# Hidden-layer output product as two fp16 halves split on GpSimd, and a reordered opening of the following attention stage

## The diff under test

In the second phase the output weights and the hidden values become fp16. ACT scales the turned hidden values by a factor worked out from the largest possible value; POOL casts each quarter to a high half and subtracts it to get a low half; PE multiplies both halves. POOL's finish of a tile is cut in two, with the four splits between its parts. The scale factors take five new small steps on DVE before the first tile. In the third phase each weight has its own load semaphore, the loads are issued in the order key bias, key weights, first rows, query weights, first context, value weights, output weights, and the turning of the weights is woven into the order of the first key, value and query products; ACT alone evicts the turned weights.

```diff
-        w_syn, w_out = sb("w_syn", [P, DC, N], F16), sb("w_out", [P, NC_, D])
+        w_syn, w_out = sb("w_syn", [P, DC, N], F16), sb("w_out", [P, NC_, D], F16)
+        h_hi, h_lo = sb("h_hi", [P, NC_, P], F16), sb("h_lo", [P, NC_, P], F16)
...
-            def finish(t):
+            def finish_first(t):
                 link = linked(pool, xr_a, 2 * t)
                 pool.wait_ge(r_ld, 16 * (t + 1))
                 link(nc.gpsimd.tensor_tensor(xb2[:], x_res[:], bet[:], ALU.add), wait=False)
                 pool.wait_ge(xres_set, t + 1)
                 nc.gpsimd.tensor_tensor(xr[:], xr[:], out_b[:], ALU.add).then_inc(xr_set, 1)
+
+            def finish_rest(t):
                 pool.wait_ge(yn_set, t + 1)
+                link = linked(pool, xr_a, 2 * t + 1)
                 link(nc.gpsimd.tensor_tensor(xr[:], yn[:], gam[:], ALU.mult))
                 pool.wait_ge(y_st, 16 * (t + 1))
                 nc.gpsimd.tensor_tensor(yo[:], xr[:], xb2[:], ALU.add).then_inc(yo_set, 1)
+            def split_hidden(t, n):
+                at = slice(n * 4, (n + 1) * 4)
+                if n == 0 and not (isinstance(t, int) and t == 0):
+                    pool.wait_ge(o_full, t)
+                hold(pool, hT_set, t * ZB + (n + 3), passed)
+                nc.gpsimd.tensor_copy(h_hi[:, at, :], hT[:, at, :]).then_inc(hhi_set, 1)
+                pool.wait_ge(hhi_set, t * ZB + (n + 1))
+                nc.gpsimd.tensor_tensor(h_lo[:, at, :], hT[:, at, :], h_hi[:, at, :], ALU.subtract).then_inc(hlo_set, 1)
+
             def tile(t, k, prev, prev2, more_z, more_ln):
                 if prev2:
-                    finish(t - 2)
+                    finish_first(t - 2)
+                if prev:
+                    for n in range(ZB):
+                        split_hidden(t - 1, n)
+                if prev2:
+                    finish_rest(t - 2)
...
             def evict_hidden(t, n):
                 act.wait_ge(hT_full, t * ZB + (n + 1))
-                nc.scalar.copy(hT[:, n * 4:(n + 1) * 4, :], tb[n % 2][:].rearrange("p (c q) -> p c q", c=4)).then_inc(hT_set, 1)
+                act.wait_ge(hlo_set, t * ZB + (n + 1))
+                nc.scalar.activation(hT[:, n * 4:(n + 1) * 4, :], tb[n % 2][:].rearrange("p (c q) -> p c q", c=4), ACT.Identity,
+                                     scale=h_up[:, 0:1]).then_inc(hT_set, 1)
...
+            nc.vector.tensor_reduce(syn_top[:], syn_b[:], AX.X, ALU.max, apply_absolute_value=True).then_inc(thr_set, 1)
+            nc.vector.tensor_scalar(top_t[:], scale[:, 0:1], float(D), syn_top[:], ALU.mult, ALU.add).then_inc(thr_set, 1)
+            nc.vector.tensor_scalar(top_t[:], top_t[:], 1e-20, 1.0 / TOP, ALU.max, ALU.mult).then_inc(thr_set, 1)
+            nc.vector.reciprocal(h_up[:], top_t[:]).then_inc(scale_set, 1)
+            nc.vector.tensor_scalar(h_down[:], top_t[:], scale[:, 1:2], None, ALU.mult).then_inc(scale_set, 1)
...
             def hidden_out(t):
                 pe.wait_ge(ob_free, t + 1)
                 for n in range(ZB):
-                    pe.wait_ge(hT_set, t * ZB + n + 3)
+                    pe.wait_ge(hlo_set, t * ZB + (n + 5))
                     for c in range(4):
                         m = n * 4 + c
-                        mm = nc.tensor.matmul(ob[:], hT[:, m, :], w_out[:, m, :], start=m == 0, stop=m == NC_ - 1)
+                        for half in (h_hi, h_lo):
+                            mm = nc.tensor.matmul(ob[:], half[:, m, :], w_out[:, m, :], start=m == 0 and half is h_hi,
+                                                  stop=m == NC_ - 1 and half is h_lo)
...
 def order_c(part):
     if part == 0:
-        todo += [("qT", -1), ("q", -1), ("qq", -1)]
-        todo += [("K", -1, 0), ("K", -1, 1), ("V", -1, 0), ("K", -1, 2), ("V", -1, 1)]
+        todo += [("w", 1), ("K", -1, 0), ("K", -1, 1), ("w", 2), ("V", -1, 0), ("K", -1, 2), ("V", -1, 1)]
+        todo += [("w", 0), ("sw", -1), ("qT", -1), ("w", 3), ("q", -1), ("qq", -1)]
...
-            for n, w in enumerate((wq, wk, wv, wo)):
-                sp.dma_start(w_raw[n][:], w.rearrange("(c p) d -> p c d", p=P)).then_inc(w_ld, 16)
+                sp.dma_start(bk_c[:], column(bk, P)).then_inc(b_ld, 16)
+            load_weight(1, wk)
             sp.dma_start(x_in[:, 0, :], x2[0]).then_inc(x_ld[0], 16)
+            load_weight(0, wq)
+            load_context(0, 0)
+            load_weight(2, wv)
+            load_weight(3, wo)
...
             query_ints(0)
+            weight_ints(0, w_raw[0])
+            weight_ints(1, w_raw[3])
+            dve.wait_ge(v_ld, 64)
+            evict_value(0, 0, -1, 0, 0)
+            evict_value(0, 0, -1, 1, 0)
+            row_scales()
             norm_first(1, 1, 0)
             query_row(0, 0, -1, 0)
             evict_query(0, 0, -1, 0)
-            evict_value(0, 0, -1, 0, 0)
-            evict_value(0, 0, -1, 1, 0)
```

More of the change, by code:

```diff
@@ L946, in phase_b @@
     UP = 1024.0
+    TOP = 16384.0
     ZB = N // 512
@@ L965, in phase_b @@
         z_scale = sb("z_scale", [P, 1])
+        syn_top, top_t, h_up, h_down = sb("syn_top", [P, 1]), sb("top_t", [P, 1]), sb("h_up", [P, 1]), sb("h_down", [P, 1])
         x_in, xn = sb("x_in", [P, D]), sb("xn", [P, D])
@@ L999, in phase_b @@
             "t_set", "e_set", "nv_set", "v_set", "u_a", "thr_a", "bad_set", "bad_full", "flag_set"))
-        hid_set, h_set, hT_full, hT_set, o_full, ob_free = (sem(n) for n in ("hid_set", "h_set", "hT_full", "hT_set", "o_full", "ob_free"))
+        hid_set, h_set, hT_full, hT_set, hhi_set, hlo_set, o_full, ob_free = (sem(n) for n in (
+            "hid_set", "h_set", "hT_full", "hT_set", "hhi_set", "hlo_set", "o_full", "ob_free"))
         xr_a, xr_set, xres_set, y_a, ymv_set, ystd_set, yn_set, yo_a, yo_set = (sem(n) for n in (
@@ L1070, in _ @@
             pool.sem_inc(yo_set, 1)
-            def finish(t):
+            pool.sem_inc(hlo_set, 4)
+            def finish_first(t):
                 link = linked(pool, xr_a, 2 * t)
@@ L1082, in finish @@
                 nc.gpsimd.tensor_tensor(yo[:], xr[:], xb2[:], ALU.add).then_inc(yo_set, 1)
+            def split_hidden(t, n):
[6 more added lines that the diff above has]
+                nc.gpsimd.tensor_tensor(h_lo[:, at, :], hT[:, at, :], h_hi[:, at, :], ALU.subtract).then_inc(hlo_set, 1)
             def tile(t, k, prev, prev2, more_z, more_ln):
                 if prev2:
-                    finish(t - 2)
-            tiles(pool, tile)
-            finish(TILES - 2)
-            finish(TILES - 1)
+                    finish_first(t - 2)
[4 more added lines that the diff above has]
+                    finish_rest(t - 2)
+            tiles(pool, tile)
+            finish_first(TILES - 2)
+            for n in range(ZB):
+                split_hidden(TILES - 1, n)
+            finish_rest(TILES - 2)
+            finish_first(TILES - 1)
+            finish_rest(TILES - 1)
         @block.scalar
@@ L1152, in _ @@
             z_root(0)
+            act.wait_ge(scale_set, 6)
             def tile(t, k, prev, prev2, more_z, more_ln):
@@ L1335, in post_first @@
                 dve.wait_ge(xr_set, t + 1)
-                nc.vector.scalar_tensor_tensor(y[:], ob[:], scale[:, 1:2], xr[:], ALU.mult, ALU.add).then_inc(ob_free, 1)
+                nc.vector.scalar_tensor_tensor(y[:], ob[:], h_down[:], xr[:], ALU.mult, ALU.add).then_inc(ob_free, 1)
                 hold(dve, ob_free, t + 2, passed)
@@ L1356, in _ @@
             dve.wait_ge(thr_set, WINDOW + 5)
+            dve.wait_ge(v_ld, 64)
+            nc.vector.tensor_reduce(syn_top[:], syn_b[:], AX.X, ALU.max, apply_absolute_value=True).then_inc(thr_set, 1)
+            dve.wait_ge(thr_set, WINDOW + 6)
+            nc.vector.tensor_scalar(top_t[:], scale[:, 0:1], float(D), syn_top[:], ALU.mult, ALU.add).then_inc(thr_set, 1)
+            dve.wait_ge(thr_set, WINDOW + 7)
+            nc.vector.tensor_scalar(top_t[:], top_t[:], 1e-20, 1.0 / TOP, ALU.max, ALU.mult).then_inc(thr_set, 1)
+            dve.wait_ge(thr_set, WINDOW + 8)
+            nc.vector.reciprocal(h_up[:], top_t[:]).then_inc(scale_set, 1)
+            nc.vector.tensor_scalar(h_down[:], top_t[:], scale[:, 1:2], None, ALU.mult).then_inc(scale_set, 1)
             dve.wait_ge(v_ld, 64)
@@ L1461, in hidden_out @@
                 for n in range(ZB):
-                    pe.wait_ge(hT_set, t * ZB + n + 3)
+                    pe.wait_ge(hlo_set, t * ZB + (n + 5))
                     for c in range(4):
                         m = n * 4 + c
-                        mm = nc.tensor.matmul(ob[:], hT[:, m, :], w_out[:, m, :], start=m == 0, stop=m == NC_ - 1)
+                        for half in (h_hi, h_lo):
+                            mm = nc.tensor.matmul(ob[:], half[:, m, :], w_out[:, m, :], start=m == 0 and half is h_hi,
+                                                  stop=m == NC_ - 1 and half is h_lo)
                 mm.then_inc(o_full, 1)
             def count_bad(t):
+                pe.wait_ge(hT_set, t * ZB + 2)
```

(90 more changed lines are left out.)

## The program it belongs to

```python
def _L0_ffn_ref(x, W_syn, b_syn, W_out, b_out, gamma, beta):       # second stage, 3200 rows of 512
    z = x_flat @ ternary_quant(W_syn).T + b_syn                     # 512 -> 2048, weights -1, 0, +1 times a scale
    topv, _ = jax.lax.top_k(z, k)                                   # k = 204 of 2048
    hidden = jnp.where(z >= topv[:, -1:], jax.nn.relu(z), 0.0)
    out = hidden @ ternary_quant(W_out).T + b_out                   # 2048 -> 512
    return layernorm(x + out, gamma, beta)

def _L1_xattn_ref(x, cond, mask, wq, bq, wk, bk, wv, bv, wo, bo):  # third stage, 32 sequences of 100 rows
    q = _w8a8_linear(x, wq, bq)                                     # rows and weights rounded to 8-bit integers
    k, v = cond @ wk.T + bk, cond @ wv.T + bv                       # 361 context rows
    attn = softmax(q @ k.T / sqrt(d) + mask)                        # 16 heads of 32
    return _w8a8_linear(attn @ v, wo, bo)
```

## Where the time went without the edit

| what | value |
|---|---|
| time, median of 3 runs | 4300.1 us (4295.57 to 4300.18) |
| the profiled execution: time, span | 4301.11 us, 4299.3 us |
| granted TensorE clock, mean share of full speed | 0.979 |
| busy share of the span: PE, DVE, ACT, POOL | 95%, 58%, 44%, 7% |
| 2600 to 2800 us, inside the second phase: PE, DVE, ACT, POOL busy | 200.00, 174.16, 151.87, 41.98 us |
| output product's matmuls (L1465), 800 records | 348.9 us |
| last store of the second phase issued | 2974.68 us |
| first scores of the third phase on PE | 3056.51 us |

### Profiler output for the unedited kernel

One profiled execution on the slowest core, in us unless ns is written; L12 is line 12 of the kernel. 1 busy time (PEld: TensorE's weight loads), 2 busy tenths in 40 slices (PEclk: granted clock), 3 DMA queues, 4 the chain that ended last, 5 costly groups with the idle time before them and its releaser, 6 DMA issues. The chain is left out here.

```text
span 4299.3 us, 62553 instructions
## 1 busy us (share of the span) xinstructions
PE 4074.6 (95%) x19148; PEld 2240.2 (52%) x19148; DVE 2495.8 (58%) x6112; ACT 1872.9 (44%) x4055; POOL 321.2 (7%) x225
## 2 busy tenths in 40 slices
PE   7999999999999999999995899995799999999998
PEld 3555555555555555555553445443455555555554
DVE  3644635526446265363554788885566666666665
ACT  2423424324244243342433777773355445554554
POOL 0000000000000000000001122222300000000000
PEclk9999999999999999999997999997899999999998
DMA  5103122041131310312203010113211011110110
GB/s 145 58 27 96 43 74 63 21 115 36 38 91 36 91 47 31 105 36 64 65 8 113 20 37 29 37 34 105 78 37 34 27 36 35 36 34 27 36 35 10
DMA packets 150608, 224.98 MB, mean 52 GB/s; under 512 B 8522, under 2 KB 77770, under 8 KB 149761
## 3 DMA queue, kind: packets, MB, share of 16 engines
q1 hardware_dynamic: 150401, 222.43, 17.1%
HBM read 178.96 MB, written 43.45 MB: 52 GB/s over the span
## 5 line engine op out<-in xcount | busy, mean ns | idle before, releaser
L796 PE MATMUL a_pj<-a_xT,a_wqo 128*128 128x400 f32 x1024 | 362.6, 506 | 6.3 <-issue 5.6
L832 PE MATMUL a_pj<-a_wv,a_cT 128*121 128x512 f32 x768 | 360.8, 592 | 0.0
L832 PE MATMUL a_pj<-a_wk,a_cT 128*121 128x512 f32 x768 | 353.7, 595 | 0.9 <-DVE a_cT L517 0.9
L2151 PE MATMUL c_pj<-c_wvT,c_cT 128*121 128x512 f32 x768 | 352.2, 594 | 0.0
L900 PE MATMUL a_pj<-a_qo,a_wqo 128*128 128x400 f32 x1024 | 350.0, 500 | 0.7 <-DVE a_qo L601 0.7
L1465 PE MATMUL b_o<-b_w_out,b_hT 128*128 128x512 f32 x800 | 348.9, 594 | 0.0
L1138 ACT ACTIVATE b_sgn<-b_w_raw,b_nt 128x2048 bf16<-128x2048 f32 x150 | 300.3, 2002 | 108.9 <-DVE b_nt L1267 67.1
L2148 PE MATMUL c_pj<-c_cT,c_wkT 128*128 128x361 f32 x1024 | 343.5, 474 | 0.0
L356 ACT ACTIVATE a_qo<-a_pj,a_bqw,a_qw 128x400 f32<-128x400 f32 x128 | 87.6, 684 | 502.9 <-PE a_pj L796 502.9
L1789 ACT ACTIVATE c_p<-c_p,c_low 100x361 f32<-100x361 f32 x512 | 301.6, 592 | 5.7 <-DVE c_low L2029 5.3
L342 ACT COPY a_pT<-a_tb 121x384 f32<-121x384 f32 x256 | 122.5, 479 | 412.7 <-PE a_tb L876 411.2
(11 more groups left out here) (260 smaller groups left out, 6298.2 us busy)
## 6 DMA issues: line engine op xcount, KB each, us to landing
a_wqo<-in_L_xattn_Wq_dram SPq DMA_DIRECT2D x32, 1024.0 KB, 5.2
a_wqo<-in_L_xattn_Wo_dram SPq DMA_DIRECT2D x32, 1024.0 KB, 5.5
ctxT<-a_cT SPq DMA_DIRECT2D x32, 726.0 KB, 4.0
c_cT<-ctxT SPq DMA_DIRECT2D x32, 726.0 KB, 5.1
a_c_in<-in_ctx_dram SPq DMA_DIRECT2D x32, 484.0 KB
c_f_in<-in_L_ffn_factors_dram SPq DMA_DIRECT2D x8, 1024.0 KB, 5.3
a_c_in<-in_ctx_dram SPq DMA_DIRECT2D x32, 238.0 KB
a_x_in<-in_x_dram SPq DMA_DIRECT2D x8, 800.0 KB
```

Source lines behind the costliest of these rows:

```text
L796: last = nc.tensor.matmul(pj_bank(part, u)[:, 0:GT], wq_set(h // 4)[:, c, h % 4 * HD:(h % 4 + 1) * HD], xT[:, c, :], start=c == 0, stop=c ...
L832: last = nc.tensor.matmul(out, cT[:, jn % 2, c, e * EW:(e + 1) * EW], w[:, c, :], start=c == 0, stop=c == DC - 1)
L2151: last = nc.tensor.matmul(out[0:EW, :], cT[:, kc, c, i * EW:(i + 1) * EW], wvT[:, c, :], start=c == 0, stop=c == DC - 1)
```

## Expected

The prediction took the second stage as bound by VectorE and its chains at least as much as by TensorE. Sum: 4300 + 58 (second stage's tiles) + 3 (setup) - 18 (third stage's opening) = 4343 us, range 4280 to 4395.

## Measured

Change in run time: +0.98%.

| | before | after |
|---|---|---|
| time, median | 4298.5 us (4295.57 to 4300.18, 4 runs) | 4341.4 us (4337.09 to 4342.14, 4 runs) |
| ratio, with its 95% interval | | 1.0098 [1.0081, 1.0116] |
| span of the profiled execution | 4299.3 us | 4335.2 us |
| last store of the second phase | 2974.68 us | 3043.72 us |
| from there to the end | 1324.6 us | 1291.5 us |

The kernel is 42.9 us slower. In the traces the second phase ends 69.0 us later and what follows is 33.1 us shorter. That makes 35.9 us, less than the medians say, as each trace is one execution: that of the kernel after was the fastest of its four (4337.09 us), that of the kernel before took 4301.11 us. Between the residual steps of two tiles there are 26.2 us (mean of twelve tiles) where there were 23.1.

A forecast was written before the change was run, and what follows sets the result against it.

The forecast's parts named there:

- TensorE's freed time: Second stage: half-price passes free 6.9 us per tile on TensorE, which mostly falls off the critical path.
- The splits lie on a loop: Second stage: four GpSimd splits of about 2.4 us delay finish and residual load: 2.6 us delay against 2.16 us slack.
- Contention between GpSimd and VectorE: Second stage: eight more GpSimd operations per tile hold up both engines, put at 2 us per tile.
- The third stage's opening: Start of third stage: separate load semaphores let key and value work start earlier, 18 us less, all carried to the end.
- The setup on VectorE: New setup steps on VectorE for the second stage, put at 3 us more.
- the 61: Second stage's predicted extra cost: 58 us over 24 tiles, about 2.4 us each, and 3 us for setup on VectorE.

## Looking back

### Why the prediction was right in the sum and not in its parts

The prediction was 4343 us, slower by 43; measured were 4341.4 us, slower by 42.9. The main cause of the measured outcome: the second stage costs 68 us more (4341.4 us against 4273.6 with the third stage's part alone), and 53 of the 68 come neither from the splits nor from the cheaper product but from having both. TensorE, left idle by the cheaper product, goes on at half its clock and turns the hidden values late, and GpSimd's splits, which wait for that turn, push its finish of a tile onto VectorE's long steps.

| second stage (third stage new in all) | no splits | splits on GpSimd |
|---|---|---|
| TensorE full: fp32 product | 4273.6 us | 4292.6 us |
| TensorE idle in part: fp16 product | 4269.5 us (low half left out) | 4341.4 us |
| TensorE full: fp16 product summed twice | not run | 4292.6 us |

**TensorE's freed time is off the critical path: that it buys little held, that it costs nothing is the step that failed.** The prediction said that 6.9 us per tile less work on TensorE would mostly buy nothing, as VectorE hardly waited for it. Where no splits were in the way it bought nothing in the second stage: 23.4 us per tile against 23.1, with 4 us less in all that lie behind the stage's last store. What the prediction did not see is that, with the splits, the free time has a price. TensorE, now idle for 7.5 us in a tile until VectorE's counting step (`b_bad`, the check of a tile's threshold), comes back at a granted clock of 0.50, the lower of its two levels, and turns (transposes) the hidden values late: the turn starts 3.56 us behind the counting step and takes 1.91 us, against 1.91 us and 1.04 us in the kernel that had the splits and kept the fp32 product. The splits stand behind that turn. The proof is the run that sums the fp16 product twice: more work on TensorE, the clock back at 1.00, 49 us faster than the changed kernel, with splits and waits unchanged. The price needs the splits as well: with none, and the low half left out, the low clock and the slow turn were there (1.92 us) and the stage hardly grew. The Trainium skill ("TensorE: Matmul & The Clock Gate", Part 1) says that the array's clock is low by default, that activity releases it, and that it has just two levels; and, under HAM oscillation, describes a loop that falls back to the low clock in every turn because it waits. The trace agrees: 0.50 behind the wait, 1.00 in the output product of the same tile.

**The splits lie on a loop: right as a place, half of it wrong as a price.** The prediction put the split of each evicted quarter (2.4 us) in front of GpSimd's finish, and the finish in front of the next residual load. The order was as said, but a split took 1.8 us (a cast of 0.61 and a subtraction of 1.16), and with TensorE at full clock the residual rows still landed 2.7 us before VectorE took them in its first step of a tile, the residual step (`b_xr`) (at 2726.85 and 2729.51 us in the kernel with splits and the fp32 product). Only with the late turn did the load come too late, and then VectorE waited 0.6 us per tile for it (9.0 us in 15 tiles).

**Contention between GpSimd and VectorE, put at 2 us per tile for the eight new GpSimd operations, was mis-sized: with TensorE full the tile grew by 0.7 us, in the changed kernel VectorE's steps grew by 2.9.** Below are the VectorE steps that changed, and one that did not, in the stretch from 2500 to 2900 us (count, then busy us, mean ns, idle before); first before, then after:

```profile
L1241 DVE SCALAR_TENSOR_TENSOR b_w_raw<-b_z,b_z_scale,b_syn_b 128x512 f32<-128x512 f32 x69 | 51.3, 743 | 0.0
...
L1277 DVE SCALAR_TENSOR_TENSOR b_below<-b_w_raw,b_cut 128x2048 f32<-128x2048 f32 x18 | 42.1, 2339 | 0.0
...
L1255 DVE SCALAR_TENSOR_TENSOR b_nt<-b_zsd,b_zmv 128x1 f32<-128x1 f32 x18 | 22.1, 1229 | 0.0
L1267 DVE SCALAR_TENSOR_TENSOR b_nt<-b_off,b_step_w,b_nt 128x1 f32<-128x1 f32 x86 | 18.9, 220 | 3.0
...
L1331 DVE TENSOR_SCALAR b_xr<-b_x_res,b_nmean,b_rstd 128x512 f32<-128x512 f32 x17 | 9.3, 547 | 4.6 <-issue 4.0
...
L1347 DVE TENSOR_SCALAR b_yn<-b_y,b_ymv,b_yrstd 128x512 f32<-128x512 f32 x17 | 9.3, 546 | 0.6
...
L1266 DVE SCALAR_TENSOR_TENSOR b_off<-b_off,b_near 128x1 f32<-128x1 f32 x17 | 2.7, 159 | 0.6
```

```profile
L1306 DVE SCALAR_TENSOR_TENSOR b_below<-b_w_raw,b_cut 128x2048 f32<-128x2048 f32 x15 | 51.6, 3438 | 0.0
L1270 DVE SCALAR_TENSOR_TENSOR b_w_raw<-b_z,b_z_scale,b_syn_b 128x512 f32<-128x512 f32 x62 | 46.0, 742 | 0.0
...
L1296 DVE SCALAR_TENSOR_TENSOR b_nt<-b_off,b_step_w,b_nt 128x1 f32<-128x1 f32 x76 | 32.2, 424 | 2.7
...
L1360 DVE TENSOR_SCALAR b_xr<-b_x_res,b_nmean,b_rstd 128x512 f32<-128x512 f32 x15 | 21.9, 1457 | 9.0 <-DMA b_x_res<-x 9.0
L1376 DVE TENSOR_SCALAR b_yn<-b_y,b_ymv,b_yrstd 128x512 f32<-128x512 f32 x15 | 14.4, 963 | 0.5
...
L1295 DVE SCALAR_TENSOR_TENSOR b_off<-b_off,b_near 128x1 f32<-128x1 f32 x16 | 9.3, 580 | 0.6
...
L1284 DVE SCALAR_TENSOR_TENSOR b_nt<-b_zsd,b_zmv 128x1 f32<-128x1 f32 x15 | 3.5, 234 | 0.0
```

Per tile, from the means: the masking step (`b_below`) 1.10 us more, the five threshold steps 1.02, the residual step 0.91, `b_yn` 0.42, `b_off` 0.42, and the first threshold step 1.00 less: 2.9 us in the sum, of the 3.1 us by which the tile grew. The steps that wait are those with two operands in SBUF, or a scaling from SBUF to SBUF; the eviction of z, which reads one operand from the accumulator bank, keeps its 0.74 us beside the same GpSimd work. The Trainium skill ("GPSIMD Engine Reference", Specifications) says that GpSimd's SBUF interfaces are shared with VectorE, with contention for VectorE instructions that have two SBUF inputs or run in a two-port mode. The steps with two SBUF operands agree with it, as the masking step's 3.44 us; in which mode the two scaling steps run (`b_xr`, `b_yn`), no run here shows. With TensorE kept full the same eight operations per tile cost 19 us in all, 0.7 us per tile, as GpSimd's finish then ends just when the masking step begins instead of lying across it, and that step keeps its mean of 2.34 us. So it is where the operations fall that costs, more than how many there are.

**The third stage's opening, put at 18 us less, gained 24** when it was changed alone. The waits were read rightly: the first weights no longer wait for the last load, and TensorE's turning starts 9.0 us after the last store of the second phase (3052.69 - 3043.72) instead of 17.1. But not all of it was carried to the end, as the prediction had it: with this part alone the first scores came 37 us sooner after that store (44.5 us against 81.8), the end of the kernel 27 us sooner. The setup on VectorE, put at 3 us, fits: the first residual step came at 2415.6 us where it had come at 2412.5.

That the sum came out is luck: the errors cancel (61 us predicted against 68 for the second stage, 18 against 24 for the third), and the 61 stood for the splits alone, which cost 19. The fault lies in the step that TensorE's freed time was neutral. By the same steps, the kernel with the splits and the fp32 product would have been put near 4343 us too, and that misses its 4292.6 us by some 50.

What stays open is how the 53 us divide between VectorE's held steps and the late residual load; a run that issued that load ahead of the older tile's store brought a new wait of 4 us per tile and does not tell. The traces give an estimate only: of the 2.4 us per tile between the kernel with splits and the fp32 product (23.8) and the changed one (26.2), the residual step and the wait before it grew by 1.2 us, the other held steps by 1.0 in the sum.

### What to carry to other kernels

Before work is taken off an engine that is busy all the time, ask what its new idle gap does: here TensorE's first steps after 7.5 us of idle ran at half the clock, and such steps may stand at the head of a chain that has just been made longer. Two changes that cost 19 us and gain 4 us alone can cost 68 us together, so a change of two parts wants both halves measured. A cheap test is to put the freed work back as plain repetition: if the kernel gets faster for it, as here by 49 us, the gap is what costs.

### What the hardware showed that was not expected

- A kernel with 32 fp16 matmuls more per tile, 800 more in all, ran 48.8 us faster (4292.6 against 4341.4 us).
- The hold between VectorE and GpSimd works in both directions: VectorE's masking step went from 2.34 to 3.44 us, and GpSimd's add that met it from 1.27 to 3.20 us.
- GpSimd's cast of 128x512 from fp32 to fp16 took 0.61 us, half of its two-operand add (1.27 us).
